# Moving each batch's state matmuls in front of the projection of its gate

## What was changed

In each round the states of batch b are now issued just ahead of the gate's projection of batch b. Before, the gate's projection of batch 0 stood ahead of the states of both batches, and that of batch 1 behind them. In the first round the waits for `cb_read` and `turned_read` come ahead of the gate's projection with them. No matmul is added, dropped or changed.

```diff
                         if n == 1:
                             pe.wait_ge(taps, G * 4 * (TAPS - 1))
-                        fill(n - 1, 1, 0)
-                        if n == 1:
                             pe.wait_ge(cb_read, G)
                             pe.wait_ge(turned_read, G * BATCH)
                         for b in range(BATCH):
                             states(n - 1, b)
-                        fill(n - 1, 1, 1)
+                            fill(n - 1, 1, b)
                         for b in range(BATCH):
                             outputs(n - 1, b)
```

## The program it belongs to

```python
proj = hidden_states @ in_proj_w.T
gate, hBC, dt = jnp.split(proj, [INTER, INTER + CONV_DIM], axis=-1)
...
hBC = jax.nn.silu((xc + conv_b[None, :, None]).transpose(0, 2, 1))
...
Y_diag = jnp.einsum('bclsh,bcshp->bclhp', M, X)
...
states = jnp.einsum('bclhn,bclhp->bchpn', B_decay, X)
...
new_states = jnp.einsum('bzjh,bzhpn->bjhpn', decay_chunk, states)
...
Y_off = jnp.einsum('bclhn,bchpn->bclhp', Cc, prev_states) * sdo[..., None]
y = (Y_diag + Y_off).reshape(b, L, H, P) + D_res
xg = scan_out * jax.nn.silu(gate)
```

## Where the time went without the edit

| | before |
|---|---|
| median of 3 runs | 1557.0 us (1555.22 to 1558.14) |
| profiled execution, its own time | 1557.15 us |
| its span | 1555.4 us |
| granted TensorE clock, mean | 0.996 |
| TensorE (PE) busy | 1531.8 us, 98% |
| VectorE (DVE) busy | 1196.7 us, 77% |
| ScalarE (ACT) busy | 1189.2 us, 76% |
| GpSimd (POOL) busy | 851.7 us, 55% |

### Profiler output for the unedited kernel

The page is one execution under the profiler, slowest core; times in us unless marked ns, Lnnn a source line. Parts: engine busy times, 40 slices in busy tenths (PEclk is TensorE's granted clock), DMA queues, the critical chain, the costliest instruction groups (busy, mean ns, idle before and its releaser), DMA issues. The chain is left out here.

```text
span 1555.4 us, 28159 instructions
## 1 busy us (share of the span) xinstructions
PE 1531.8 (98%) x9852; PEld 1286.4 (83%) x9852; DVE 1196.7 (77%) x1991; ACT 1189.2 (76%) x2300; POOL 851.7 (55%) x634
## 2 busy tenths in 40 slices
PE   8999999999999999999999999999997999999999
PEld 6788888888888888888888888888886888888887
DVE  5867778777777777787877777777777988878884
ACT  4665689989899999999999999899997544444441
POOL 2253377777777777877787777777776000000000
PEclk9999999999999999999999999999998999999999
DMA  3021367676766677676767566767677644434411
GB/s 132 28 95 68 118 190 236 203 234 204 215 225 207 232 210 230 203 235 201 237 199 242 195 228 209 226 213 225 215 210 273 241 160 162 138 119 150 163 55 54
DMA packets 199644, 286.98 MB, mean 185 GB/s; under 512 B 16976, under 2 KB 118480, under 8 KB 197328
## 3 DMA queue, kind: packets, MB, share of 16 engines
q1 hardware_dynamic: 199504, 285.18, 56.2%
HBM read 212.76 MB, written 38.80 MB: 162 GB/s over the span
## 5 line engine op out<-in xcount | busy, mean ns | idle before, releaser
L61 PE MATMUL bank<-x_hi,w_hi 128*128 128x512 f32 x1152 | 465.0, 404 | 0.0
L62 PE MATMUL bank<-x_lo,w_hi 128*128 128x512 f32 x1152 | 451.4, 392 | 0.0
L63 PE MATMUL bank<-x_hi,w_lo 128*128 128x512 f32 x1152 | 449.8, 390 | 0.0
L897 ACT ACTIVATE em<-rows,cs_tok 128x128 f32<-128x128 f32 x1024 | 312.2, 388 | 0.0
L278 DVE SCALAR_TENSOR_TENSOR hs_pre<-bank,par,hs_pre 128x511 f32<-128x511 f32 x378 | 281.3, 744 | 39.9 <-ACT hs_pre L270 30.4
L1057 POOL TENSOR_TENSOR cg<-grow,c_ch 128x768 f32<-128x768 f32 x128 | 233.7, 1848 | 80.6 <-DVE em L977 80.6
L159 POOL TENSOR_TENSOR w_lo<-w_raw,w_hi 128x1024 fp32r<-128x1024 f32 x73 | 173.9, 2382 | 160.1 <-ACT w_hi L155 144.5
L61 PEld LDWEIGHTS bank<-x_hi,w_hi 128*128 128x128 f32 x1152 | 217.0, 188 | 53.3 <-issue 10.6
L63 PEld LDWEIGHTS bank<-x_hi,w_lo 128*128 128x128 f32 x1152 | 216.9, 188 | 47.2
L62 PEld LDWEIGHTS bank<-x_lo,w_hi 128*128 128x128 f32 x1152 | 217.2, 189 | 40.9 <-issue 0.5
L969 DVE STREAM_TRANSPOSE xd<-hs_rows 128x512 f32<-128x512 f32 x128 | 142.0, 1110 | 67.0 <-DMA hs_rows<-hs 66.8
(11 more groups left out here) (179 smaller groups left out, 2618.9 us busy)
## 6 DMA issues: line engine op xcount, KB each, us to landing
rows<-cs_rows SPq DMA_DIRECT2D x128, 512.0 KB, 7.5
grow<-cs_grow SPq DMA_DIRECT2D x128, 384.0 KB, 5.5
w_raw<-w_pairs SPq DMA_DIRECT2D x73, 512.0 KB, 6.7
hs_rows<-hs SPq DMA_DIRECT2D x512, 64.0 KB, 2.2
gated<-gate SPq DMA_DIRECT2D x128, 256.0 KB, 7.0
g_raw<-gated SPq DMA_DIRECT2D x15, 2048.0 KB, 8.1
cb<-w_out SPq DMA_DIRECT2D x16, 1024.0 KB, 4.9
x_plus_ffn<-m_sb SPq DMA_DIRECT2D x8, 256.0 KB, 2.0
```

Source lines behind the costliest of these rows:

```text
L61: pe.matmul(out, a_hi, b_hi, start=first, stop=False)
L62: pe.matmul(out, a_hi, b_lo, start=False, stop=False)
L63: return pe.matmul(out, a_lo, b_hi, start=False, stop=last)
L897: act.activation(em[:, b, h, c], rows[:, b, h, bass.ts(c, CH)], ACT.Relu, scale=-1.0, bias=cs_at(t, b, c, h)).then_inc(s[DROPS[b]], 1)
```

## On the chip

About level: a run takes 0.45% more time than it did.

The kernel takes 1562.42 us after the change (median of 10 runs, 1559.2 to 1564.8) and 1555.4 us before it (median of 10, 1553.36 to 1558.14). The ratio is 1.0045, with a 95% interval of 1.0037 to 1.0054: slower by 0.45%, about 7 us.

The account below looks back on a forecast made before the run. The prediction took TensorE to bound the stage the change touches. It added 5.8 us for the extra returns and 0.8 us for the first and last rounds to 1557.0 us, giving 1563.6 us, between 1560.3 and 1566.8 us.

Parts of the forecast that it names:

- TensorE bounds the stage: In 160 us of the middle of the stage, TensorE is busy for all 160.00 us, ScalarE for only 145.03.
- Coming back from the states costs 0.09 us: First projection pass behind the states to the second: 0.32 us against the usual 0.23; going into the states is free.
- The states show no start-up that a shorter run would pay again: The 12 state passes take 1.26 us, 0.105 each, so splitting their block adds no start-up cost.
- the term of 64 x 0.09 = 5.8 us: One more return from states to projection in each of 64 rounds, at 0.09 us each, adds 5.8 us.
- brings no new wait in a common round: Batch 0's states start 2.7 us sooner, but their operand xw is ready with 1.4 us of room left.
- The ends of the stage: First and last round together add about 0.8 us; the last round's wait moves in front of batch 0.
- The rival: Return cost halved or hidden behind short blocks, earlier states remove small waits: about 1556 us; within 0.2% was given 13%.

## Review

### Why the prediction was right, and where one of its steps was not

The forecast was 6.6 us more (1563.6 from 1557.0 us), and 7.0 us more were measured (1562.42 from 1555.4 us). The time and the direction were right, and so was the claim that the loss lies inside TensorE's stream in the common rounds. The step that gives most of the time was not, and the number came out near by luck.

A round here is the work for one tile of two heads. Passes are the matmuls of 512 columns of a projection, 12 for each batch; the states are 3 matmuls of 128x128 for each batch, two records of the profile each.

The main cause: each of the change's two blocks of states holds 3 matmuls, an odd number, and behind an odd number the next 12 projection passes take 0.030 us longer. With 12 records split so that both blocks are even (two and four matmuls), with the same two returns, the round takes 15.733 us; with the change's three and three it takes 15.793 us, and with one and five 15.793 us. These 0.060 us are three quarters of the 0.080 us by which a common round grew from 15.713 us. In the 62 rounds from 2 to 63 they make 3.7 us. The return and the split as such give the other 0.020 us a round.

- "TensorE bounds the stage" was right. It is busy for 160.00 of 160 us before and after. ScalarE and VectorE got shorter by some 7 us each in the whole kernel, and it bought nothing.
- "Coming back from the states costs 0.09 us" is half of a reading. The distance is there: the first pass stands 0.31 to 0.32 us from the second in the old and the new return, against 0.227 for a common one. But that first pass starts early, 0.031 us behind the last state record, where the records stand 0.112 us apart, so a return costs 0.01 us and not 0.09.
- "The states show no start-up that a shorter run would pay again" is the step that failed, and it failed the other way: a new block saves. Blocks of 2, 6 and 12 records took 0.14, 0.59 and 1.26 us, so a block costs 0.112 us a record less 0.083 us once. The row gave 1.26 / 12 = 0.105 as the price of each record. The mean over one block can't tell a price per record from a constant. So the term of 64 x 0.09 = 5.8 us was, net of this and with the small steps into the states (0.007 us) and behind the first pass (0.004 us), about 0.02 us a round, or 1.3 us in 62. With six returns a round the kernel took only 1560.61 us, where 0.08 us a return would have made about 1580.
- What filled the gap wasn't in the forecast at all: the slower passes behind an odd block, 3.7 us. A term 4.5 us too large and a missing one of 3.7 us nearly cancelled, which is luck.
- The earlier place of the states "brings no new wait in a common round" held: none is seen, and the operand `xw` of batch 0 was ready 1.46 us ahead of its states, where 1.4 us of room was forecast. With both blocks together in front of both gates, so that the states of batch 1 also come sooner, the quiet round stayed at 15.713 us but in 12 rounds the states of batch 1 waited for their `xw`, and the kernel took 1558.2 us against 1555.62 us.
- The ends of the stage were put at 0.8 us and show 1.2 in the profiled pair (0.66 and 0.54). With the old order kept in the first and the last round the kernel took 1560.88 us, 1.5 us less than the full change. How much of it is the change's isn't well known: the last round, in the old order, ranged from 15.4 to 17.15 us between outputs over eight traces, and took 17.69 us in the change. In the last round the batches' two waits of 1.22 and 2.29 us became one of 5.16 us, and the 12 passes behind it ran at a granted clock of 0.50, the level of 1.2 GHz.
- The rival, that the 0.09 us would be "halved or hidden behind a short block", was near the truth in size, but the 0.09 us is offset behind every block, the long one too. It was wrong about the time (1556 us), by the odd number.

The sum of what was found is 3.7 + 1.3 + 1.2 = 6.2 us of the 7.0 measured; the interval of the ratio allows 5.8 to 8.4.

What makes an odd block slow the passes behind it is not settled. The number of records isn't it: in float32 the slow blocks have 2, 6, 10 and 14 records, the quick ones 4, 8 and 12. With the states in float32r, where a matmul is one record, the passes behind a block of three are slow too: they stand in the same pattern of distances, one pass later, and take 2.83 us up to the next states although the first distance is 0.03 us shorter. An even block was not tried in float32r. It isn't the place, the length, or the work of other engines at that moment, since the extra matmul alone turned it both ways. Nor is it the semaphore waits ahead of the matmuls: blocks with one batch's waits were quick with 2 and 4 matmuls and slow with 1, 3 and 5, and blocks with both batches' waits quick with 6 and slow with 7.

The Trainium skill bears on the line through the blocks. "TensorE: Matmul & The Clock Gate", section "LDWEIGHTS (loading the stationary operand)", gives the load of weights in ns as the number of columns over 1.2; an estimate from it for 128 columns is 107 ns. The trace shows each load of the states as 0.192 us long, but their starts are 0.112 us apart, near that estimate. By that rule the loads, not the 128 columns that stream through, would set the pace of the states. No run here separates the two.

The same page of the Trainium skill, in the section on back-to-back matmuls ("Wait — 56ns, not 53.3ns?"), measures 215.7 ns between matmuls of 512 columns at the high clock. Here, in float32r, the quickest steady distance is 227 ns, and 231 ns in the mean behind an odd block, so the measurement decides for this kernel.

### What to carry to other kernels

- Read the price of a block of small matmuls from blocks of two lengths, or from the distances of its single records up to the next kind. A mean over one block hides a constant; here it hid 0.083 us a block, nearly as much as the 0.09 us of coming back, so splitting a block was nearly free.
- Where TensorE never waits, a change of order is judged by the mean distances between starts, piece by piece of a round. 0.030 us in a piece that comes 124 times is 3.7 us.
- If states must stand between projections, try blocks with an even number of matmuls: two and four took 15.73 us a round, three and three 15.79. Do it with a trace at hand, since the reason isn't known.

### What the runs showed of the hardware that was not expected

- Behind an odd number of state matmuls in float32, passes 2 to 12 of the next projection stand 0.231 us apart in the mean, in a fixed pattern (0.233, 0.236, 0.224, 0.231, 0.236, 0.228, 0.233, 0.231, 0.227, 0.227), the same for both batches and in four kernels. Behind an even number they are at 0.227 from the third pass on.
- The first 11 passes behind the outputs show nearly the same pattern in every kernel (24 passes take 5.62 us, which is 5.45 at 0.227), though the outputs are 28 matmuls. With six returns a round the 24 passes took 5.58 us. Neither is explained.
- A block of float32 matmuls of 128x128 between projections takes 0.112 us a record less 0.083 us, from 2 records to 14. The 0.08 us lies at its end: the first pass behind it starts 0.031 us behind the last record.
- After 3.1 to 5.2 us of waiting in the last round, in one or two pieces, TensorE's first passes stood 0.43 us apart (granted clock 0.50, the level of 1.2 GHz, over 1184 to 1188 us both before and after the change). The 12 passes behind the states took 3.7 to 5.2 us in the ten traces, where 2.9 us is usual: how soon the passes were back at 0.23 us differed.
